# Decoder layer on one core: norm terms spread by transposes, and other places for a few steps of the tail

**Trace summary.** One profiled execution on the slowest core, in us unless ns is written; L12 is line 12 of the kernel. 1 busy time (PEld: TensorE's weight loads), 2 busy tenths in 40 slices (PEclk: granted clock), 3 DMA queues, 4 the chain that ended last, 5 costly groups with the idle time before them and its releaser, 6 DMA issues.

```text
span 792.4 us, 14394 instructions
## 1 busy us (share of the span) xinstructions
PE 771.5 (97%) x4192; PEld 607.2 (77%) x4194; DVE 706.3 (89%) x906; ACT 549.8 (69%) x1145; POOL 593.8 (75%) x488
## 2 busy tenths in 40 slices
PE   8989999999999999999999999999999999999987
PEld 7867787788778777787788777887787777878743
DVE  5999999989898989999899988899899989999774
ACT  4687776767766766766767766677767677788464
POOL 6478877787797887788787887788777976788512
PEclk9999999999999999999999999999999999999999
DMA  7463344434434434343434434543444345541001
GB/s 219 162 236 118 122 160 148 145 134 160 149 117 158 159 132 143 148 159 124 148 138 172 159 108 144 172 157 98 146 167 172 131 161 185 183 164 42 13 1 53
DMA packets 43793, 111.12 MB, mean 140 GB/s; under 512 B 5748, under 2 KB 6644, under 8 KB 43764
## 3 DMA queue, kind: packets, MB, share of 16 engines
q1 hardware_dynamic: 43444, 109.71, 40.7%
q0 software_dynamic: 320, 1.05, 0.3%
HBM read 109.30 MB, written 1.44 MB: 140 GB/s over the span
## 4 chain that ended last, share of the span: by engine, by line
PE 88%; DVE 7%; issue 2%; ACT 1%; POOL 1%; DMA 1%; POOLq 0%; SPq 0%; DVEq 0%
PE ps_in L1370 17%; PE ps_in L1372 15%; PE ps_in L1371 15%; PE ps_y L1484 8%; PE ps_o L1370 7%; PE ps_o L1372 7%; PE ps_o L1371 7%; PE ps_t L1446 3%; PE ps_y L1487 3%; DVE hid L1049 1%; PE ps_t L1496 1%; PE ps_t L1458 1%; DVE stats L1251 1%; DMA res<-in_x 1%; PE ps_o L1689 1%
## 5 line engine op out<-in xcount | busy, mean ns | idle before, releaser
L535 POOL TENSOR_TENSOR w_lo<-raw,w_hi 128x512 fp32r<-128x512 f32 x144 | 233.5, 1642 | 102.3 <-ACT w_hi L655 101.0
L1370 PE MATMUL ps_in<-h_hi,w_hi 128*128 128x512 f32 x560 | 226.2, 404 | 0.7 <-DVE gate L1068 0.7
L1372 PE MATMUL ps_in<-h_hi,w_lo 128*128 128x512 f32 x560 | 219.1, 391 | 0.0
L1371 PE MATMUL ps_in<-h_lo,w_hi 128*128 128x512 f32 x560 | 217.9, 389 | 0.0
L710 ACT ACTIVATE e<-e,nag 128x256 f32<-128x256 f32 (+1 forms) x512 | 183.6, 444 | 4.1 <-DVE nag L1119 4.1
L1049 DVE SCALAR_TENSOR_TENSOR hid<-ps_in,curc,hid 128x510 f32<-128x510 f32 x183 | 136.1, 744 | 4.4
L1370 PEld LDWEIGHTS ps_in<-h_hi,w_hi 128*128 128x128 f32 x560 | 105.0, 187 | 31.1 <-issue 10.1
L566 POOL TENSOR_TENSOR e<-e,gm 128x512 f32<-128x512 f32 x64 | 99.5, 1555 | 32.4 <-DVE gm L1093 27.6
L1372 PEld LDWEIGHTS ps_in<-h_hi,w_lo 128*128 128x128 f32 x560 | 105.1, 188 | 23.3
L1371 PEld LDWEIGHTS ps_in<-h_lo,w_hi 128*128 128x128 f32 x560 | 105.3, 188 | 20.2
L675 ACT ACTIVATE hid<-ps_in,curc 128x512 f32<-128x512 f32 x61 | 47.4, 777 | 102.7 <-PE ps_in L1372 102.6
(11 more groups left out here) (235 smaller groups left out, 1169.2 us busy)
## 6 DMA issues: line engine op xcount, KB each, us to landing
e<-acs_rows SPq DMA_DIRECT2D x64, 768.0 KB, 4.5
raw<-in_w_in SPq DMA_DIRECT2D x144, 256.0 KB, 4.8
rawo<-in_w_out SPq DMA_DIRECT2D x64, 256.0 KB, 4.1
craw<-in_ctx SPq DMA_DIRECT2D x8, 256.0 KB, 4.7
res<-in_x SPq DMA_DIRECT2D x4, 256.0 KB, 3.6
acs_rows<-z SPq DMA_DIRECT2D x3, 128.0 KB, 2.0
rawo<-in_w_dt SPq DMA_DIRECT2D x1, 256.0 KB, 4.8
perm_row<-in_perm SPq DMA_DIRECT2D x1, 256.0 KB, 3.4
```

Source lines behind the costliest of these rows:

```text
L535: pool.tensor_tensor(w_lo[:, slot, :], raw[:, slot, :], w_hi[:, slot, :].bitcast(F32), ALU.subtract).then_inc(s_lo, 1)
L1370: pe.matmul(dst, lh, rh, start=first, stop=False)
L1371: pe.matmul(dst, lh, rl, start=False, stop=False)
L1372: return pe.matmul(dst, ll, rh, start=False, stop=last)
```

**Timings so far.**

| what | value |
|---|---|
| median of 3 runs | 792.56 us (792.37 to 793.35) |
| the profiled execution: time, span | 794.21 us, 792.4 us |
| PE busy | 771.5 us (97%) |
| DVE busy | 706.3 us (89%) |
| ACT busy | 549.8 us (69%) |
| POOL busy | 593.8 us (75%) |
| chain that ended last | PE 88%, DVE 7%, issue 2% |

**Task.**

```python
x = x + mamba2(layernorm(x))            # x: (2, 256, 512), 128 heads of 64, 8 groups
x = x + fake_quant(layernorm(x)) @ fake_quant(ctx)     # ctx: (2, 512, 512), 8-bit steps
x = x + ffn(layernorm(x))

def ffn(x):                              # 512 tokens of 512 features
    t = x[:, perm].reshape(512, 16, 32)
    t = gelu(einsum('bhd,hdm->bhm', t, up))            # m = 128
    t = einsum('bhm,hmd->bhd', t, down)
    return t.reshape(512, 512)[:, argsort(perm)]
```

**Change tried.** The norm terms are spread by transposes of a broadcast column in place of matmuls of that column with the identity. The front half (tiles 0 and 1) is spread right behind the transposes of the features, where four matmuls of no use stood; the back half stays behind the high parts of the first two takes. The second down product is issued behind the ups 6 and 7. On DVE the fourth one-hot moves ahead of the back half's quantisation scales, and the row terms of the back half move behind the first of the two statistics that followed them.

```diff
@@ VectorE
             moments(back)
             one_hot(2)
+            one_hot(3)
             quant_scales(back)
             dve.wait_ge(s_q1t, 1)
             dve.tensor_copy(q1T[:, 0, 2:4, :], ...)
             row_terms(front)
             round_norm(2)
             round_norm(3)
-            one_hot(3)
             add_product(0)
             add_product(1)
-            row_terms(back)
             dve.wait_ge(s_px, 2)
             statistics(0)
+            row_terms(back)
             statistics(1)
             moments(front)
             add_product(2)
@@ TensorE
-            def keep_busy(bank, count):
-
-                for _ in range(count):
-                    pe.matmul(bank, ones_b[:, :], q2[:, 0, :], start=True, stop=True, skip_group_check=True)
-
@@ spread_terms
                     for t in range(two.start, two.stop):
-                        last = pe.matmul(out_bank(b)[:, t * P:(t + 1) * P], term[:, t:t + 1].to_broadcast([P, P]),
-                                         ident[:, :], start=True, stop=True, skip_group_check=True)
+                        last = pe.transpose(out_bank(b)[:, t * P:(t + 1) * P], term[:, t:t + 1].to_broadcast([P, P]),
+                                            ident[:, :])
                 return last
@@
             turn_features(3).then_inc(s_ft, 1)
-            keep_busy(out_bank(3), WARM_B)
+            spread_terms(slice(0, 2))
             pe.wait_ge(s_tp, DK)
@@
             take_part(0, f_hi)
             take_part(1, f_hi)
-            spread_terms(slice(0, 2))
             spread_terms(slice(2, 4)).then_inc(s_sp, 1)
             take_part(0, f_lo).then_inc(s_p, 1)
@@
             up_pair(5)
             down_product(0)
-            down_product(1)
             up_pair(6)
             up_pair(7)
+            down_product(1)
             down_product(2)
             down_product(3)
```

More of the change, by code:

```diff
@@ L39 @@
 WARM = 16
-WARM_B = 4
 MAGIC = 1.5 * 2.0 ** 23
```

**After the run.** Run time stayed within half a per cent, down by 0.21%.

The changed kernel takes 791.35 us in the median of 20 runs (789.96 to 792.44), the kernel before 792.98 us in 20 runs of the same comparison (791.71 to 794.54). The ratio is 0.9979, with a 95% interval of 0.9972 to 0.9985: 1.2 to 2.2 us are gained, 1.6 between the medians.

A forecast was written before the change was run, and what follows sets the result against it. PE was taken to bound the last 40 us, with POOL's four stores then ending the kernel. The spread's 1.33 us was part of 1.7 saved in all, DVE 0.1 at most; 792.56 - 1.75 = 790.8 us, 8 in 10 between 789.9 and 791.9.

The forecast's parts named there:

- The spread: On PE between the takes' high and low parts: eight transposes, four in PE's pause, leave 0.45 us on the path, saving 1.33.
- The downs: On PE near the end: the second down no longer delays ups 6 and 7; last down 2.2 us earlier in all.
- the fourth falls at about 787.5: 1.7 us saved in all.: POOL's fourth indirect store, ending the kernel: first issue at 783.5, stores 1.27 to 1.51 us apart, 1.7 us saved in all.
- The rival on the first store: At POOL's first store: if it hangs on the second copy, only about 0.6 us is gained; no separate chance given.
- DVE, forecast at 0.1 us either way: DVE's reordered one-hot and statistics ahead of the takes: DVE freed by half a microsecond, but 0.1 us at most, either way.
- The two waits that the prediction named: On DVE ahead of the takes: the last products and ACT's high parts bind, limiting the effect to 0.1 us.
- The way to a slower kernel: In the tail: without keep-busy matmuls the granted clock falls, PE work takes some 8 us more, 800 us; slower 0.05.

**Why the prediction was right, and the term that it mis-sized.**

The main cause of the measured outcome (791.35 us, ratio 0.9979) is the spread of the norm terms (rstd and shift of each token, put on all partitions by PE): of the 1.48 us by which the way from the tail's first instruction to its last store got shorter, 1.32 are PE time taken off the path between the high and low parts of the first two takes. With that part of the change alone, the time from the first take to the last store fell from 21.19 to 19.87 us; with all of it, to 19.72.

The forecast was 790.8 us, with a range of 789.9 to 791.9; the measured median is 0.55 us above it. Most of that is the starting point: the forecast subtracted 1.75 us (its own steps had given 1.7) from a median of three runs, 792.56, where 20 runs gave 792.98. From there it would have been 791.23, 0.12 us below the measurement. Which side of a gain of 0.2% the result would fall on was luck: the measured 0.21% has an interval of 0.15 to 0.28%.

**The spread, forecast at 1.33 us.** The prediction counted PE's records (16 for eight fp32 matmuls, eight for eight fp32 transposes) and put the front half of them into PE's pause ahead of the first take. Measured: 1.32 us. Between the high and low parts of the takes the spread holds PE for 0.44 us where it held it for 1.78. With the new places but still matmuls, 0.87 us were gained, since even the front half's matmuls fit into the pause; transposes there gave the other 0.45. The Trainium skill's "FP8 and Floating Point Precision" (TensorE Precision Notes) states that true fp32 takes four passes through the array. The trace agrees for the matmuls of the kernel before: one of 128 columns takes 0.22 us, about what one fp32r matmul of four times as many columns, 512, takes there (0.23).

**The downs, forecast to bring the last down 2.2 us forward, together with the spread, and the end far less.** The last of PE's down products did come 2.18 us earlier (19.08 to 16.90 us behind the first take), as the second one, put behind the ups 6 and 7, no longer holds those back. The prediction said that POOL, which issues the four stores, would then set the end, and it did: with the downs' order alone changed, the last down came 0.87 us earlier, the last store 0.17, and the time was the same (ratio 1.0). With the third store left out of the changed kernel, the last store started 0.71 us earlier, right behind its copy.

**The term that was mis-sized: "the fourth falls at about 787.5: 1.7 us saved in all."** This, on the fourth and last store, took the first one's start at 783.5 and the four stores at their closest spacing, 4.05 us from first to fourth. The first one came as forecast (15.51 us behind the first take, forecast 15.47), but first to fourth took 4.21, so that the last store moved by 1.47 us and not 1.7. The larger part of the difference, 0.17 us, is a wait that the prediction left out: the second store now waits for the second bank, whose copy ends at 783.53, 0.29 us ahead of the store; at the closest spacing the store would have started at 783.65. That copy belongs to the down that was put behind the ups. With the downs' order alone changed, the gap between the first two stores is the same 0.47 us, and with the spread alone changed it is 0.30, so the order of the downs brings the wait. The two ups take 1.34 us in the chain of waits, where they took about 1.07 before; at 1.07 the copy would be done 0.27 us earlier, more than the 0.17 (an estimate). Up 7 waits for the bank that gelu 5 frees at 780.51, and up 6 started at 780.37. That this wait lengthens the ups was not tried.

**The rival on the first store** (it hangs on the second copy, so only 0.6 us is gained) had read the chain of the kernel before, which leads to the first store through the second copy. It falls: in the changed kernel the first store starts at 782.14 and the second copy at 782.84. In all six traces the first store starts 0.94 us behind the first copy, where a later store that waits for its copy starts 0.27 to 0.29 us behind it.

**DVE, forecast at 0.1 us either way.** Measured: nothing. From the token sums, the tail's first step on DVE, to the first take it is 21.10 us in the changed kernel and 21.10 in the one with the spread alone, where DVE's order is that of before. The two waits that the prediction named took the gain back. Counted from the token sums, DVE's rstd of the front half came 0.60 us earlier (16.37 against 16.97). Then DVE idles 0.22 us for the third context product, and the two sums that follow take 1.61 us where they took 1.41, which leaves 0.10 us. At the low parts, which need ACT's high parts, 0.01 us is left (20.31 against 20.32). The chain of waits now comes out of the context products (1.91 us on PE) where it came out of DVE's statistics.

**The clock.** The way to a slower kernel, a lower granted clock without the keep-busy matmuls, did not come: PE paused for 1.02 us and the granted clock stayed 1.00, the 2.4 GHz level, from 764.6 to 784 us, when the last down had started. The price of 8 us that the prediction gave it was worked out from no row, and no run here has a lower clock in the tail's PE work, so it stays open.

**How much of it a timing shows.** The change gained 1.6 us between medians and 1.48 on the traces' way through the tail. The single executions of a kernel scatter by 2.5 to 2.8 us, and the six profiled executions scatter ahead of the code that was changed: the tail's first instruction starts anywhere from 744.99 to 747.62 us.

**What to carry to other kernels.**

Count the records that an instruction form leaves on the critical engine, and look for a pause on that engine whose inputs are already there: here the pause brought 0.87 us with the form of before, and the cheaper form another 0.45. The two overlap, so a share measured in one order is not the worth of the step by itself. Before reordering work to bring the last result forward, look at what issues behind it: a row of stores with a minimum pace gives back what the compute engine gains, unless the first of them moves up too. And when an effect is smaller than the scatter between executions, measure distances between two instructions of one trace, from the last common point before the change, and first see how well they agree between kernels that share that code (here within 0.02 us).

**What the runs showed of the hardware.**

- An fp32 transpose of 128 by 128 leaves one record and costs 0.11 us of PE; an fp32 matmul of the same shape leaves two and costs 0.22 us. The Trainium skill's "TensorE: Matmul & The Clock Gate" (Terms) gives the transpose mode as four times faster for fp32; here it was twice as fast, and the measurement decides.
- The first indirect store of the kernel starts 0.94 us behind the copy that it waits for and takes 1.21 us on POOL; the later ones start 0.27 to 0.29 us behind theirs, or 0.30 behind the store before, and take 0.96. Why the first is slower was not tried.
- From the start of the last store to the end of the span it is 3.11 to 3.19 us in all six profiled executions, 0.96 of it POOL's own. The Trainium skill's "DMA: Bandwidth & Descriptors" (Anatomy of one DMA) gives a DMA issued by GpSimd about 2.0 us fixed and its bytes at 436 GB/s, from which 2.6 us is an estimate for the 256 KB of one store. The profile of the changed kernel has 2.7 to 2.8 us from issue to landing.
